# Two-layer gated Mamba and FFN block: projections and convolutions of the later quarters move into the first recurrence

**Trace summary.** The page is one execution under the profiler, slowest core; times in us unless marked ns, Lnnn a source line. Parts: engine busy times, 40 slices in busy tenths (PEclk is TensorE's granted clock), DMA queues, the critical chain, the costliest instruction groups (busy, mean ns, idle before and its releaser), DMA issues. The chain is left out here.

```text
span 572.2 us, 5105 instructions
## 1 busy us (share of the span) xinstructions
PE 504.6 (88%) x1426; PEld 259.3 (45%) x1426; DVE 425.6 (74%) x535; ACT 296.6 (52%) x499; POOL 300.9 (53%) x271
## 2 busy tenths in 40 slices
PE   5618889369999999999999989989998899999995
PEld 2203233144444344443444334435564555688883
DVE  3288987787878799996968699898789794244442
ACT  2584645544345744343344833544877772455552
POOL 0126773264756348571634368786467664264541
PEclk9657999859999999999999999998999999999999
DMA  7900000151223425230232143232233500010001
GB/s 218 330 18 1 1 1 5 39 181 38 73 73 96 112 75 146 73 100 30 60 89 67 48 127 112 74 97 69 73 103 116 137 15 0 1 37 2 0 1 37
DMA packets 26045, 41.14 MB, mean 72 GB/s; under 512 B 4425, under 2 KB 10233, under 8 KB 26017
## 3 DMA queue, kind: packets, MB, share of 16 engines
q1 hardware_dynamic: 26016, 40.82, 23.9%
HBM read 39.56 MB, written 1.25 MB: 71 GB/s over the span
## 5 line engine op out<-in xcount | busy, mean ns | idle before, releaser
L912 POOL TENSOR_TENSOR hC<-hs,Cs 128x512 f32<-128x512 f32 x128 | 182.9, 1444 | 97.2 <-DVE hs L1089 56.3
L1089 DVE TENSOR_TENSOR_SCAN hs<-dA,dBu 128x512 f32<-128x512 f32 x128 | 151.7, 1213 | 10.3 <-ACT dA L753 3.5
L521 PE MATMUL Y<-hC,id_sb 128*128 128x512 f32 x256 | 121.3, 602 | 0.0
L753 ACT ACTIVATE dA<-delta,nA 128x510 f32<-128x510 f32 x128 | 86.6, 687 | 59.8 <-DVE hs L1089 57.2
L605 PE MATMUL PB<-xT,wr 128*128 128x512 f32 x384 | 100.4, 411 | 5.3 <-DVE act_t L1195 2.0
L601 PE MATMUL PB<-xF,w_sb 128*128 128x512 f32 (+1 forms) x208 | 95.9, 604 | 3.5 <-DVE xT L1139 1.3
L605 PEld LDWEIGHTS PB<-xT,wr 128*128 128x128 f32 x384 | 73.0, 192 | 28.3 <-issue 7.2
L646 PE MATMUL DN<-act_t,w_sb 128*128 128x512 f32 (+1 forms) x168 | 78.9, 599 | 0.4 <-DVE act_t L1195 0.4
L521 PEld LDWEIGHTS Y<-hC,id_sb 128*128 128x128 f32 x256 | 47.3, 191 | 56.5 <-issue 50.9
L942 POOL TENSOR_TENSOR act_t<-thf,cbs 128x512 f32<-128x512 f32 (+1 forms) x26 | 38.8, 1492 | 60.2 <-ACT cbs L859 53.6
L1082 DVE TENSOR_TENSOR dBu<-du,Bs 128x1024 f32<-128x1024 f32 x48 | 68.4, 1424 | 1.2 <-DMA Bs<-rows 1.0
(11 more groups left out here) (134 smaller groups left out, 572.9 us busy)
## 6 DMA issues: line engine op xcount, KB each, us to landing
Bs<-rows SPq DMA_DIRECT2D x48, 256.0 KB, 3.6
Cs<-rows SPq DMA_DIRECT2D x48, 256.0 KB, 3.4
w_sb<-in_w1T SPq DMA_DIRECT2D x1, 1584.0 KB, 10.7
w_sb<-in_w3T SPq DMA_DIRECT2D x1, 1584.0 KB, 14.1
w_sb<-in_w2T SPq DMA_DIRECT2D x1, 1536.0 KB, 17.4
sp_q<-in_ctxT SPq DMA_DIRECT2D x4, 256.0 KB, 2.6
x_sb<-in_x SPq DMA_DIRECT2D x1, 1024.0 KB, 7.1
pk<-in_pkG SPq DMA_DIRECT2D x4, 256.0 KB, 2.6
```

Of the source, the lines that this page charges most:

```text
L521: nc.tensor.matmul(Y[j][:, :], id_sb[:, :], hC[:, j, s % RC, :], start=False, stop=(n == DS - 1)).then_inc(y_done[j], 1)
L753: nc.scalar.activation(dA[j][:, :].rearrange("p (b l) -> p b l", b=HB)[:, :, 1:L], delta[:, ph % 2, j, :, 1:L], ACT.Exp, scale=nA[:, ph // ...
L912: nc.gpsimd.tensor_tensor(hC[:, j, s % RC, :], hs[:, s % RH, j, :], Cs[:, s % RBC, :], ALU.mult).then_inc(hc_ready, 1)
L1089: nc.vector.tensor_tensor_scan(hs[:, s % RH, j, :], dA[j][:, :], dBu[:, s % RU, j, :], 0.0, ALU.mult, ALU.add).then_inc(h_ready, 1)
```

**Timings so far.**

| what | before |
|---|---|
| time, median of 3 runs | 574.11 us (572.69 to 574.55) |
| profiled execution: time / span | 574.03 us / 572.2 us |
| TensorE matmuls busy | 504.6 us (88%), 1426 |
| VectorE busy | 425.6 us (74%), 535 |
| ScalarE busy | 296.6 us (52%), 499 |
| GpSimd busy | 300.9 us (53%), 271 |
| mean granted TensorE clock | 0.948 |

**Computes.**

```python
x = x + tanh(g_xattn[0]) * mamba0(ctx_1024, z=layernorm(x))
x = x + tanh(g_ffn[0])   * moe(layernorm(x))            # 8 experts, top 2, and a shared one
x = x + tanh(g_xattn[1]) * mamba1(ctx_1024, z=layernorm(x))
x = x + tanh(g_ffn[1])   * mlp_nvfp4(layernorm(x))      # gate, up, gelu, down; 4-bit weights

def mamba(h, z, ...):                       # h: ctx_1024, the same in both layers
    x = silu(conv4(in_proj_w @ h) + conv_b) # per channel, 256 channels
    dt_low, Bm, Cm = split(x_proj_w @ x)    # 8, 16 and 16 rows
    dt = softplus(dt_proj_w @ dt_low + dt_proj_b)
    for t in range(256):                    # 16 states per channel
        state = state * exp(dt[t] * A) + (dt[t] * x[t]) * Bm[t]
        y[t] = sum_n(state * Cm[t])
    return (y + D * x) * silu(z)
```

**Modification.** The preparation's steps 0 and 1 become steps of their own, `inp` (`i`) and `conv` (`c`), one for each half of the channels. Those of all four quarters stand in ORDER ahead of the first FFN tile; the results for quarters 2 and 3 are kept in a new tile `early`, and their tanh and u stay at the old places (`p2.1`, `p3.1`, `p2.2`, `p3.2`). The whole preparation of quarter 1 stands around the start of the first recurrence, with tiles of its own in `early`; the second half of its convolution is made on VectorE instead of TensorE. The context is loaded once and kept in `act_t`, and four waits guard the shared tiles. The rest of ORDER is laid out anew.

```diff
-    return range(NJ) if ph else range(1)
+    return range(NJ) if ph > 1 else range(1)
...
-p0.0 p0.1 p0.2 p0.3 z0.0 p0.4 z0.1 z0.2 z0.3 p0.5 p0.6 z0.4 lead0 s0.0 s0.1 s1.0 s1.1 s2.0 s2.1 s3.0 s3.1 s4.0
-   s4.1 s5.0 s5.1 s6.0 s6.1 s7.0 s7.1 p1.0 s8.0 s8.1 s9.0 s9.1 s10.0 s10.1 s11.0 s11.1 p1.1 s12.0 s12.1 p1.2
-   p1.3 s13.0 s13.1 s14.0 s14.1 s15.0 p1.4 s15.1 gate0.0 gate0.1 p1.5 p1.6 lead1 gate0.2 gate0.3 x1.0 s16.0
-   s16.1 x1.1 s17.0 x1.2 p2.0 s17.1 s18.0 x1.3
-up1.0 tanh1.0 mul1.0 x1.4 s18.1 s19.0 cb1.0 s19.1 z1.0
-up1.1 z1.1 down1.0 tanh1.1 mul1.1 cb1.1
-up1.2 s20.0 tanh1.2 mul1.2 s20.1 s21.0 cb1.2 s21.1 s22.0 down1.1 s22.1 p2.1
-up1.3 s23.0 tanh1.3 down1.2 p2.2 mul1.3 cb1.3 s23.1
-up1.4 s24.0 tanh1.4 s24.1 mul1.4 cb1.4 p2.3 s25.0 z1.2
...
+i0.0 i0.1 c0.0 c0.1 i1.0 i1.1 p0.2 p0.3 p0.4 z0.0 z0.1 z0.2 z0.3 c1.0 c1.1 p0.5 p0.6 z0.4 lead0 p1.2 p1.3 s0.0
+   s0.1 s1.0 p1.4 s1.1 s2.0 p1.5 p1.6 s2.1 s3.0 s3.1 s4.0 i2.0 s4.1 s5.0 s5.1 c2.0 i2.1 s6.0 s6.1 s7.0 s7.1 c2.1
+   i3.0 s8.0 s8.1 s9.0 s9.1 c3.0 s10.0 s10.1 s11.0 i3.1 s11.1 s12.0 s12.1 s13.0 s13.1 s14.0 s14.1 s15.0 lead1
+   s15.1 gate0.0 gate0.1 gate0.2 c3.1 gate0.3 s16.0 x1.0 s16.1 x1.1 s17.0 s17.1 x1.2 s18.0 x1.3
+up1.0 tanh1.0 mul1.0 x1.4 s18.1 cb1.0
+up1.1 s19.0 s19.1 z1.0 z1.1 tanh1.1 mul1.1 cb1.1
+up1.2 tanh1.2 down1.0 s20.0 s20.1 s21.0 s21.1 mul1.2 cb1.2 down1.1 s22.0 p2.1
+up1.3 s22.1 down1.2 tanh1.3 s23.0 s23.1 p2.2 mul1.3 cb1.3
+up1.4 tanh1.4 s24.0 s24.1 mul1.4 cb1.4 p2.3 s25.0 s25.1
...
-up2.0 tanh2.0 mul2.0 x2.4 p3.0 cb2.0 down1.12 post1.0 post1.1
-up2.1 tanh2.1 s38.0 down2.0 unpack2 mul2.1 cb2.1
-up2.2 tanh2.2 s38.1 s39.0 mul2.2 cb2.2 s39.1 p3.1 s40.0 down2.1 deq2 unpack4 z2.0 s40.1 s41.0
-up2.3 tanh2.3 s41.1 mul2.3 cb2.3 z2.1
-up2.4 tanh2.4 mul2.4 cb2.4 down2.2 p3.2 p3.3 down2.3 deq4 z2.2
...
+up2.0 tanh2.0 mul2.0 x2.4 down1.12 cb2.0 post1.0 post1.1
+up2.1 tanh2.1 s38.0 s38.1 unpack2 mul2.1 cb2.1 p3.1
+up2.2 tanh2.2 down2.0 s39.0 s39.1 s40.0 mul2.2 down2.1 cb2.2 deq2
+up2.3 tanh2.3 s40.1 down2.2 unpack4 s41.0 mul2.3 cb2.3
+up2.4 tanh2.4 p3.2 p3.3 mul2.4 cb2.4 down2.3 deq4
...
-            keys += {0: [(2 * at[0] + j, "in") for j in range(NJ)], 1: [(2 * at[0] + j, "conv") for j in conv_halves(at[0])],
-                     3: [(at[0], "x")], 4: [(2 * at[0] + j, "dt") for j in range(NJ)]}.get(at[1], [])
+            keys += {3: [(at[0], "x")], 4: [(2 * at[0] + j, "dt") for j in range(NJ)]}.get(at[1], [])
+        elif what == "inp":
+            keys.append((2 * at[0] + at[1], "in"))
+        elif what == "conv" and at[1] in conv_halves(at[0]):
+            keys.append((2 * at[0] + at[1], "conv"))
...
-        ctx_sb = sp_q
...
-        with nc.sbuf_tensor("xF", [P, 2, 2, HT], F32) as xF:
+        with nc.sbuf_tensor("early", [P, 6, NJ, HT], F32) as early:
             pass
+        xF = early[:, 0:2, :, :]
+        acc_of = [acc, early[:, 2, :, :], early[:, 2, :, :], early[:, 3, :, :]]
+        ln_of = [acc, early[:, 2, :, :], acc, acc]
+        sig_of = [sig, early[:, 3, :, :], sig, sig]
+        onep_of = [onep, early[:, 4, :, :], onep, onep]
+        u2_of = [u2, early[:, 5, :, :], u2, u2]
...
+        ctx_sb = act_t
...
+            sp.dma_start(ctx_sb[:, 1, :], ctxT[:, HT:2 * HT]).then_inc(ld_c, 16)
...
-            def context(ph):
-                sp.wait_ge(du_ready, 2 * ph)
-                if ph > 1:
-                    sp.wait_ge(rows_written, 16 * (ph - 1))
-                sp.dma_start(ctx_sb[:, :], ctxT[:, (ph % 2) * HT:(ph % 2 + 1) * HT]).then_inc(ld_c, 16)
...
+            def inp(ph, j):
+                ly, pj = ph // 2, 2 * ph + j
+                if pj == 0:
+                    pe.wait_ge(ld_p, N_P)
+                if pj == 2:
+                    pe.wait_ge(ld_c, 16)
+                nc.tensor.matmul(passing((pj, "in"), xs_ready, pj + 1)[:, :], in_sb[:, ly, j * P:(j + 1) * P],
+                                 ctx_sb[:, ph % 2, :], start=True, stop=True).then_inc(xin_ready, 1)
+            def conv(ph, j):
+                if j not in conv_halves(ph):
+                    return
+                ly, pj = ph // 2, 2 * ph + j
+                pe.wait_ge(taps_ready, 2 * ly + 2)
+                if ph < 2:
+                    xc = passing((pj, "conv"), sig_ready, pj + 1)
+                else:
+                    xc = passing((pj, "conv"), acc_ready, pj - 3)
+                pe.wait_ge(xs_ready, pj + 1)
+                xin = sig_of[ph][:, j, :]
+                nc.tensor.matmul(xc[:, :], taps[ly][:, j, DC - 1, :], xin, start=True, stop=False)
+                to = xc[:, :].rearrange("p (b l) -> p b l", b=HB)
+                xin = xin.rearrange("p (b l) -> p b l", b=HB)
+                for d in range(1, DC):
+                    mm = nc.tensor.matmul(to[:, :, d:L], taps[ly][:, j, DC - 1 - d, :], xin[:, :, 0:L - d],
+                                          start=False, stop=(d == DC - 1))
+                mm.then_inc(xc_ready, 1)
...
+            def inp(ph, j):
+                ly, pj = ph // 2, 2 * ph + j
+                act.wait_ge(xin_ready, pj + 1)
+                if ph == 2:
+                    act.wait_ge(du_ready, 2)
+                src = PB[bank_of[pj, "in"]]
+                if j not in conv_halves(ph):
+                    nc.scalar.activation(acc_of[ph][:, j, :], src[:, :], ACT.Identity,
+                                         scale=ev[:, ly, j, DC - 1:DC], bias=ev[:, ly, j, CB:CB + 1])
+                nc.scalar.activation(sig_of[ph][:, j, :], src[:, :], ACT.Copy).then_inc(xs_ready, 1)
+            def conv(ph, j):
+                ly = ph // 2
+                if ph == 0:
+                    act.wait_ge(consts_ready, 1)
+                if j not in conv_halves(ph):
+                    act.wait_ge(conv_done, ph + 1)
+                    nc.scalar.activation(sig_of[ph][:, j, :], acc_of[ph][:, j, :], ACT.Tanh, scale=0.5).then_inc(sig_ready, 1)
+                    return
+                act.wait_ge(xc_ready, conv_count(ph, j))
+                xc = PB[bank_of[2 * ph + j, "conv"]][:, :]
+                if ph >= 2:
+                    act.wait_ge(du_ready, 4)
+                ins = nc.scalar.activation(acc_of[ph][:, j, :], xc, ACT.Identity, bias=ev[:, ly, j, CB:CB + 1])
+                if ph >= 2:
+                    ins.then_inc(acc_ready, 1)
+                else:
+                    nc.scalar.activation(sig_of[ph][:, j, :], xc, ACT.Tanh, scale=0.5,
+                                         bias=hB[:, ly, j:j + 1]).then_inc(sig_ready, 1)
...
+                if st == 1:
+                    act.wait_ge(acc_ready, 2 * (ph - 1))
+                    if ph == 3:
+                        act.wait_ge(du_ready, 2 * ph)
+                        nc.scalar.activation(sig_of[ph][:, j, :], acc_of[ph][:, j, :], ACT.Tanh, scale=0.5).then_inc(sig_ready, 1)
...
+                    if ph:
+                        act.wait_ge(dtr_ready, 2 * ph)
+                    if ph == 1:
+                        act.wait_ge(bc_ready, 1)
+                    if ph > 1:
+                        act.wait_ge(rows_written, 16 * (ph - 1))
...
+                    if k == 3:
+                        act.wait_ge(u_ready, 2 * PH)
...
+                if fi == 2 * T0:
+                    for j in range(NJ):
+                        act.wait_ge(y_done[j], sums(DS, j))
...
+                if fi == 0:
+                    pool.wait_ge(xin_ready, 2 * PH)
...
+            def conv(ph, j):
+                if j in conv_halves(ph):
+                    return
+                ly = ph // 2
+                dve.wait_ge(xs_ready, 2 * ph + j + 1)
+                xin = sig_of[ph][:, j, :].rearrange("p (b l) -> p b l", b=HB)
+                to = acc_of[ph][:, j, :].rearrange("p (b l) -> p b l", b=HB)
+                for d in range(1, DC):
+                    ins = nc.vector.scalar_tensor_tensor(to[:, :, d:L], xin[:, :, 0:L - d], ev[:, ly, j, DC - 1 - d:DC - d],
+                                                         to[:, :, d:L], ALU.mult, ALU.add)
+                    if d < DC - 1:
+                        link(ins)
+                ins.then_inc(conv_done, 1)
...
+                    if ph > 1:
+                        for j in range(NJ):
+                            dve.wait_ge(y_done[j], sums([0, 2 * DS][ph - 2], j))
...
+                if n == 0:
+                    dve.wait_ge(acc_ready, 4)
```

More of the change, by code:

```diff
@@ L90, in conv_halves @@
 def conv_halves(ph):
-    return range(NJ) if ph else range(1)
+    return range(NJ) if ph > 1 else range(1)
 def conv_count(ph, j):
-    return 2 * ph + j if ph else 1
+    return [1, 2, 3, 5][ph] + j
 def ahead(s, d):
@@ new lines @@
+up1.0 tanh1.0 mul1.0 x1.4 s18.1 cb1.0
[3 more added lines that the diff above has]
+up1.4 tanh1.4 s24.0 s24.1 mul1.4 cb1.4 p2.3 s25.0 s25.1
+up1.5 z1.2 tanh1.5 s26.0 s26.1 unpack0 mul1.5 cb1.5 p2.4 down1.3 down1.4 deq0
+up1.6 tanh1.6 s27.0 s27.1 p2.5 mul1.6 cb1.6
+up1.7 tanh1.7 down1.5 s28.0 z1.3 s28.1 mul1.7 cb1.7
```

(151 more changed lines are left out.)

68 lines of the change are left out of this document (18 added, 50 removed).

**Predicted.** The prediction took TensorE to set the pace from about 128 us on, and VectorE to lead in the first recurrence before that. It summed 574.1 - 16 - 2 + 4 = 560 us, range 549 to 571 us.

**Effect.** The kernel now needs 1.6% less time.

The changed kernel took 564.4 us (median of 4 runs, 563.26 to 566.78) against 574.1 us before: a ratio of 0.984 (95% interval 0.980 to 0.988), 9.7 us faster. The profiled execution took 566.78 us, with a span of 565.0 us and a mean granted TensorE clock of 0.953. The forecast was 560 us, in a range of 549 to 571 us. The profiled execution is the slowest of the four, so the two profiles differ by less than the medians: 7.2 us by their spans (565.0 and 572.2 us).

What follows compares the result with a forecast made beforehand.

Steps and rivals of the forecast that it cites:

- 16 us of TensorE work off the path: Quarters 2 and 3's projections and convolutions, 19.1 us in the rows, leave the stretch TensorE saturates; overlap leaves 16 us gained.
- 2 us gained ahead of the first FFN tile: Before the first FFN tile, VectorE's 5.0 us tanh wait mostly goes, less a few microseconds of new work and waits: 2 us.
- 4 us given back as new waits for VectorE: In the long stretch VectorE's load rises from 86% towards 90%, TensorE has less work to fill in: 4 us lost.
- VectorE sets the pace as soon as TensorE has less to do: After 128 us VectorE's recurrences set the pace, the 16 us return as waits: about 581 us; chance of slower 0.07.

**Why the prediction was right, and where its sum was off.**

The direction and the range held: 560 us was forecast, 564.4 us was measured. The gain was 9.7 us where 14 us had been forecast. Of the three terms of the sum one held and two failed, and the new order of the steps, on which most of the gain hung, had no term.

**The main cause.** The kernel became faster because the projections and convolutions of the last two quarters, about 15 us of TensorE work at full clock, left the two FFN stages (those of quarters 0 and 1, from about 130 us on) in which TensorE sets the pace, and because the steps in those stages were laid out anew, so that TensorE did not wait instead. It needs both. With matmuls of that size put back into the new order the kernel took 580.7 us; with the work moved but the order of before from the first FFN tile on it took 572.0 us, which cannot be told from the kernel before.

| | order of before | new order |
|---|---|---|
| work out of the FFN stages | 572.0 us | 564.4 us |
| work put back | 579.1 us | 580.7 us |

The work cost 16.3 us in the new order and 7.1 us in the old one; the new order was worth 7.6 us without the work and nothing measurable with it.

**16 us of TensorE work off the path.** The prediction took this from the busy time of the moved groups. This step held. The two FFN stages lost 7.9 us of busy time at TensorE though 7.3 us less of clock was granted, together about 15 us; the rest, quarter 2's projection, left the place just ahead of the first FFN tile, where it had taken 3.8 us at half clock.

**2 us gained ahead of the first FFN tile.** The prediction expected a wait of VectorE to go and few new ones to come. This step failed, with its sign: the tile started 2.3 us later, although quarter 2's projection was gone from ahead of it. VectorE's wait of 5.0 us for the convolution's tanh did go, to 0.5 us. But ScalarE takes its steps in order, and the work that came into the first recurrence stood ahead of the decays that VectorE's scans need: VectorE waited 5.5 us for the softplus, and 6.8 us for decays, which had cost it 1.2 us before. The prediction had followed the new work on VectorE and TensorE, and not ScalarE's queue. With quarter 1's steps from u to the softplus put back to the end of the recurrence, and its projection and convolution among the scans, VectorE waited 15.8 us for decays; the kernel took 567.1 us, and the first FFN tile started another 3.3 us later. That part of the change is worth 0 to 3 us.

**4 us given back as new waits for VectorE.** The cause was wrong: new waits did not come. TensorE's idle time in the two FFN stages did not rise (8.3 us after, 8.8 us before), though VectorE's load in the first of them went up to 115.06 of 125.60 us. What was given back in the profiled execution is clock, for which the sum had no term: the granted clock of the two stages fell from 0.99 and 1.00 to 0.96 and 0.97, about 7 us. So a forecast loss of 4 us was met by a loss of another kind, which is luck. About 2 us of it lie at the start: the clock was 0.50 from 123.1 to 136.7 us, 5.7 us into the first FFN tile, where the kernel before had half clock for 2.0 us of its first tile. About 5 us lie in three short falls inside the stages. Four matmul calls as filler in TensorE's idle time ahead of the first tile brought the stretch from 123.1 to 136.7 us to 0.87 and the second tile 2.3 us forward, at 562.85 us; the intervals of the two kernels overlap.

**The rival: VectorE sets the pace as soon as TensorE has less to do.** The prediction gave this as the strongest way to slower, with all 16 us coming back as waits. It is half true. In the order of before TensorE did wait for the other engines once its work was gone: 15.8 us of idle time in the two stages, for 8.8 us in the kernel before and 8.3 us in the new order. At the longest wait (5.1 us) a dequantisation, the moments of a layer norm and three scans stood ahead of the FFN tile's product on VectorE, at a place where a convolution had kept TensorE busy before. Moving a single step, ScalarE's unpacking of a weight chunk, brought nothing (572.1 us). The prediction did not price the new order; without it 7.6 of the 9.7 us are gone.

What stays open: which of the many moves in the new order took away the idle time, and how much of the lower clock in the FFN stages belongs to the change. Between runs of nearly the same stages the granted clock differed (0.99 in both with the preparation of quarter 1 late, 0.96 and 0.97 with it early), and one execution of each kernel was profiled. Over the whole span the clock did not fall (0.953 after, 0.948 before).

**What to carry to other kernels.**

Where several engines take one fixed list of steps, work that leaves the busiest engine may become time only if the list is laid out again. Here the old list was fitted to that work, and part of its place turned into waits (574.1 us before, 572.0 us with the old list, 564.4 us with a new one). So test work and order apart, and also together. And when work moves to a place where an engine "has room", follow it through every queue that takes part: it is the engine that copies the results, not the one that computes them, that may stand in the way.

**What the runs showed of the hardware.**

The granted clock fell for a short stretch although TensorE had not been idle. In the changed kernel it is 1.00 for 14.5 us in which TensorE was busy without a gap, then 0.51 in the next 3.5 us:

```profile
170.00:184.50 14.50, 14.50 (x34) 5.80 (x32) 13.79 (x18) 9.45 (x18) 9.39 (x7) 1.00 0.34 79
184.50:188.00 3.50, 3.50 (x5) 1.51 (x5) 3.12 (x3) 3.50 (x8) 0.00 (x0) 0.51 0.41 112
```

What TensorE did just before it fell, and behind that:

```profile
182.23 0.50 PE L651 MATMUL PB<-cT,low_high 64*128 64x512 f32 x1
182.66 1.98 PE L518 MATMUL PB<-sp_q,dt_sb 8*128 8x512 f32 x4
184.57 5.36 PE L675 MATMUL DN<-act_t,w_sb 128*128 128x512 f32 x8
```

The first two are a product over 64 rows and four passes over 8 rows. The kernel before ran the same two groups at 184.84 to 187.25 us and kept its full clock, so these rows do not settle what sets off such a fall. There were two more in the two FFN stages of the changed kernel, with a clock of 0.53 from 307.3 to 310.9 us and from 355.1 to 358.7 us; TensorE had been idle for 0.56 us at the start of the one and for 1.12 us ahead of the other. In each of the three, 1.7 us of clock were not granted (the share not granted, times the length).
